# Chunk 0's x transposed by PE, first dt weights cast into their ring, and weight passes spread over more slots

## The diff under test

Chunk 0's x is no longer stored and read back transposed: TensorE transposes the four normalised tiles (eight parts "tr", each of four 128x128 matmuls against the identity), and ScalarE copies them to `xqF`. The first two tiles of dt weights are cast by GpSimd's transfers straight into the ring `wF` and stored to memory from there; the casts of dt tiles 2 and 3 and of the first z weights follow without the waits that they had. The 128 passes over the gate and up weights go over 304 slots instead of 240, with seven buffers instead of six, and with three from slot 244 on, where the memory of the others is needed; their loads are put earlier (11 slots ahead instead of 6) and their stores later. Chunk 1's x is loaded with a longer lead. Many stores and turning loads get one to three slots more before SyncE comes to them, and the z units and FFN units of stages 1 to 3 are spread more evenly.

```diff
@@ -68,8 +68,8 @@
...
 
-        nx = [0, 0, 3, 9, 2, 0, 0, 0, 0, 0, 0, 0, 9, 9, 0, 0]
-        nf = [8, 10, 6, 0, 8, 9, 9, 9, 9, 9, 9, 9, 1, 0, 8, 8]
+        nx = [0, 0, 3, 9, 2, 2, 2, 0, 2, 0, 2, 0, 2, 8, 0, 0]
+        nf = [8, 10, 6, 0, 8, 8, 8, 8, 8, 8, 8, 8, 8, 0, 8, 8]
         if ch == 1:
@@ -99,7 +99,8 @@
...
 def first_parts():
-    out = [(-50 + 2 * c, (("x", 0, c), 0)) for c in range(EC)]
+    out = [(BEGIN + 4 + 2 * tg + h, (("tr", tg, h), 0)) for tg in range(4) for h in range(2)]
+    out += [(-50 + 2 * c, (("x", 0, c), 0)) for c in range(EC)]
     out += [(-18 + s, q) for s, q in enumerate(dt_parts(0, 0))]
@@ -118,7 +119,7 @@
...
 STREAMS = [[], first_parts(), [], [(_t, (("ms", _m), 0)) for _m, _t in
-                                   ((0, 72), (1, 136), (2, SL + 150))]]
+                                   ((0, 88), (1, 164), (2, SL + 150))]]
 for _ch in range(NCH):
@@ -222,10 +223,10 @@
...
     if _key[0] == "dt":
-        put("sp", _t + 1, "wstore", _key)
-        put("sp", _t + 3, "wturn", _key)
+        put("sp", _t + (2 if _t > 0 else 1), "wstore", _key)
+        put("sp", _t + (6 if _t > 0 else 3), "wturn", _key)
     elif _key[0] == "z":
-        put("sp", _t + 1, "zstore", _key)
+        put("sp", _t + 3, "zstore", _key)
     elif _key[0] == "bc":
@@ -247,8 +248,8 @@
...
                 put("dve", _t2 + 6, "ln2c", _p, 2 * _h + i)
-                put("sp", _t2 + 7, "iqstore", _p, 2 * _h + i)
-            put("sp", _t + 13, "iqturn", _p, _h)
+                put("sp", _t2 + 8, "iqstore", _p, 2 * _h + i)
+            put("sp", _t + 15, "iqturn", _p, _h)
     elif _key[0] == "d":
@@ -265,18 +266,18 @@
...
             put("dve", _t + 5 + 2 * i, "q2", _p, 2 * _h + i)
-            put("sp", _t + 6 + 2 * i, "q2store", _p, 2 * _h + i)
-        put("sp", _t + 10, "q2turn", _p, _h, 0)
-        put("sp", _t + 10, "q2turn", _p, _h, 1)
+            put("sp", _t + 7 + 2 * i, "q2store", _p, 2 * _h + i)
+        put("sp", _t + 13, "q2turn", _p, _h, 0)
+        put("sp", _t + 13, "q2turn", _p, _h, 1)
 
...
 for _tg in range(4, 8):
-    XT.append(("n", _tg, 8 * (_tg - 4) + 2, 8 * (_tg - 4) + 7))
+    XT.append(("n", _tg, 6 * (_tg - 4) + 1, 6 * (_tg - 4) + 9))
 for _tg in range(8, 16):
-    XT.append(("n", _tg, (_tg - 6) * N + 2, (_tg - 6) * N + 7))
+    XT.append(("n", _tg, (_tg - 6) * N + 2, (_tg - 6) * N + 10))
 for _p in range(NCH):
@@ -295,8 +296,8 @@
...
         put("dve", _t2 + (1 if _tg < 4 else 3), "ln1", _tg)
-        put("sp", _t2 + (2 if _tg < 4 else 4), "xnstore", _tg)
-put("sp", BEGIN + 12, "xnturn", 0)
+        if _tg >= 4:
+            put("sp", _t2 + 5, "xnstore", _tg)
 put("sp", 36, "xnturn", 1)
@@ -305,14 +306,29 @@
...
                                       for j in range(32)]):
-    PREP.append((_pass, _m, _j, _i * 15 // 8 + 6))
+    PREP.append((_pass, _m, _j, _i * 19 // 8 + 6))
 for _i, (_pass, _m, _j) in enumerate([(a, 2, j) for a in ("abs", "tern")
...
 NP0 = 128
-RP = 6
+RP = 7
+PBUF, PCOUNT, PBEFORE = [], [], []
 for _i, (_pass, _m, _j, _t) in enumerate(PREP):
-    put("sp", _t - (6 if _i < NP0 else 2), "pload", _i)
+    if _i >= NP0:
+        PBUF.append(RP + (_i - NP0) % 3)
+    else:
+        PBUF.append(_i % RP if _t < SL - 12 else 4 + _i % 3)
+    _same = [j for j in range(_i) if PBUF[j] == PBUF[_i]]
+    PCOUNT.append(len(_same) + 1)
+    PBEFORE.append(_same[-1] if _same else None)
+for _i, (_pass, _m, _j, _t) in enumerate(PREP):
+    _free = -10**6
+    if PBEFORE[_i] is not None:
+        _q = PREP[PBEFORE[_i]]
+        _free = _q[3] + (0 if _q[0] == "abs" else 2 if PBEFORE[_i] < NP0 else 1)
+    _t0 = max(_t - (11 if _i < NP0 else 4), _free + 1, 0)
+    assert _t0 < _t, (_i, _t0, _t)
+    put("sp", _t0, "pload", _i)
     if _pass == "abs":
@@ -320,7 +336,7 @@
...
         put("act", _t + (2 if _i < NP0 else 1), "sign", _i)
-        put("sp", _t + (3 if _i < NP0 else 2), "pstore", _i)
+        put("sp", _t + (5 if _i < NP0 else 3), "pstore", _i)
 
@@ -337,29 +353,35 @@
...
                if w[0] == "ln2c"])
+
+
+def nb_value(n):
+
+    return 16 * (n // 2 - 1)
+
+
 NB_TERN = sum(t < PREP[NP0][3] for t, _, _ in NB)
...
 NBUSE = {(k, i): n for n, (_, k, i) in enumerate(NB)}
-NB_TERN = sum(t < PREP[NP0 + 32][3] for t, _, _ in NB)
-assert all(t < PREP[NP0 + 32][3] or t > PREP[-1][3] + 2 for t, _, _ in NB)
 LN = {w[1:]: n for n, w in enumerate(
...
     for _g in range(4):
-        _t = (_p + 1) * SL + _g + 3
+        _t = (_p + 1) * SL + (_g + 3 if _g < 3 else 10)
         put("sp", _t, "yload", _p, _g)
...
     put("pool", _k * N + N + 3, "gate", _k)
-    put("sp", _k * N + N + 4, "ystore", _k)
+    put("sp", _k * N + N + 7, "ystore", _k)
     put("sp", _k * N + N - 2, "zload", _k)
...
 CASTS = ([(BEGIN + i, "x", i) for i in range(8)]
-         + [(BEGIN + 8, "dt", 0), (-8, "z", 0), (-1, "dt", 1)]
+         + [(BEGIN + 8, "first", 0), (BEGIN + 9, "first", 1),
+            (BEGIN + 10, "dt", 1), (BEGIN + 11, "z", 0)]
          + sorted([(32 * j - 62, "dt", j) for j in range(2, 8)]
@@ -400,12 +422,17 @@
...
         _t = max(NEED[_w] - _lead, BEGIN + 20)
+        if _w[0:2] == ("wdt", 0) and _w[2] < 2:
+            assert _i == _w[2]
+            put("sp", -3 + _i, "firststore", _i)
+            continue
         if _w[1] == 0 and _w[0] in ("wdt", "wz"):
...
         if _i >= _size:
-            _t = max(_t, DONE[RING[_r][_i - _size]][0] + 1)
+            _done = DONE[RING[_r][_i - _size]][0]
+            _t = max(_t, _done + (3 if NEED[_w] - _done > 8 else 1))
         assert _t < NEED[_w], (_w, _t, NEED[_w])
@@ -643,11 +671,10 @@
...
                 n = NBUSE["n", tg]
-                sp.wait_ge(s_nbst[n % 2], 16 * (n // 2 + 1))
+                sp.wait_ge(s_nbst[n % 2], nb_value(n))
             if ch > 1:
                 sp.wait_ge(s_part, part_value(("z", ch - 1, EC - 1)))
-            dst = xqF if ch == 0 else xnF
-            sp.dma_start(out=dst[:, :], in_=xn_s[ch].rearrange("d t j -> (d t) j"),
+            sp.dma_start(out=xnF[:, :], in_=xn_s[ch].rearrange("d t j -> (d t) j"),
                          transpose=True).then_inc(s_xnF, 16)
@@ -655,6 +682,8 @@
...
                     sp.wait_ge(s_part, DONE[RING["F"][i - RF]][1])
+                    if i - RF < 2:
+                        sp.wait_ge(s_wdst, 32)
                 dst = blk(wF, i % RF, 2048)
@@ -691,6 +720,11 @@
...
 
+        def first_store(i):
+            sp.wait_ge(s_first[i], 16)
+            sp.dma_start(out=wdt_s[i * 128:i * 128 + 128, :], in_=blk(wF, i, 2048)
+                         ).then_inc(s_wdst, 16)
+
         def w_store(key):
@@ -740,10 +774,6 @@
...
                     sp.wait_ge(s_part, part_value(("d", p - 1, 0, 1)))
-                else:
-                    for s in s_pst0:
-                        sp.wait_ge(s, 16 * 16)
-                    sp.wait_ge(s_psgn, 64)
             for s in s_ybst:
@@ -812,28 +842,24 @@
...
             m, j = PREP[i][1:3]
-            if i < NP0:
-                if i == 0:
-                    sp.wait_ge(s_wxst, 64)
-                    sp.wait_ge(s_part, part_value(("x", 0, EC - 1)))
-                s, before = s_pl0[i % RP], i - RP
-            else:
-                n = i - NP0
-                if n == 0:
-                    sp.wait_ge(s_ln2, 4)
-                    for s in s_x1st:
-                        sp.wait_ge(s, 32)
-                    for b, s in enumerate(s_nbst):
-                        sp.wait_ge(s, 16 * ((NB_TERN + 1 - b) // 2))
-                s, before = s_pl1[n % 3], i - 3 if n >= 3 else -1
-            if before >= 0 and PREP[before][0] == "abs":
+            if i == 0:
+                sp.wait_ge(s_wxst, 64)
+                sp.wait_ge(s_part, part_value(("x", 0, EC - 1)))
+            elif i == NP0:
+                sp.wait_ge(s_ln2, 4)
+                for s in s_x1st:
+                    sp.wait_ge(s, 32)
+                for b, s in enumerate(s_nbst):
+                    sp.wait_ge(s, nb_value(NB_TERN - 1 - (NB_TERN + 1 + b) % 2))
+            before = PBEFORE[i]
+            if before is not None and PREP[before][0] == "abs":
                 sp.wait_ge(s_pabs, abs_value(before))
-            elif before >= 0:
+            elif before is not None:
                 sp.wait_ge(s_psgn, tern_index(before) + 1)
...
                          in_=w_ffn[m][rows, j % 4 * 1024:j % 4 * 1024 + 1024]
-                         ).then_inc(s, 16)
+                         ).then_inc(s_pl[PBUF[i]], 16)
 
@@ -903,9 +931,11 @@
...
                     gp.wait_ge(s, 16)
-            elif (kind, j) in (("z", 0), ("dt", 1)):
-                gp.wait_ge(s_wt[0 if kind == "z" else 1], 16)
-            if i >= 3:
+            elif (kind, j) == ("dt", 2):
+                gp.wait_ge(s_wt[1], 16)
+            if i >= 3 and CASTS[i - 3][1] == "first":
+                gp.wait_ge(s_first[CASTS[i - 3][2]], 16)
+            elif i >= 3:
                 gp.wait_ge(s_cast[i - 3], 16)
@@ -913,6 +943,10 @@
...
```

(51 more changed lines are left out.)

## The program it belongs to

```python
# layer: x is (8, 2048, 1024); per core (2048, 1024)
x = x + mamba(layernorm(x))
x = x + ffn(layernorm(x))

def mamba(x):                                  # D_INNER 2048, STATE 16
    x_ssm, z = split(x @ W_in.T)
    B, C = x_ssm @ W_B.T, x_ssm @ W_C.T
    dt = softplus(x_ssm @ W_dt.T + b_dt)
    A = -exp(A_log)
    h = exp(min(dt * A, 20)) * h + dt * B * x_ssm     # scan over 2048 steps
    y = (einsum('bdn,bn->bd', h, C) + x_ssm * D) * silu(z)
    return y @ W_out.T * sigmoid(output_gate)

def weight_quant(w):                           # ternary
    scale = 1.0 / clip(mean(abs(w)), 1e-05)
    return clip(round(w * scale), -1.0, 1.0) / scale
def act_quant(x):
    scale = 127.0 / clip(max(abs(x), axis=-1), 1e-05)
    return clip(round(x * scale), -128.0, 127.0) / scale
def bitlinear(x, w): return act_quant(x) @ weight_quant(w).T
def ffn(x): return bitlinear(silu(bitlinear(x, w_gate)) * bitlinear(x, w_up), w_down)
```

## Where the time went without the edit

| what | value |
|---|---|
| median of 3 runs | 2627.1 us (2601.86 to 2688.89) |
| the profiled execution | 2616.47 us, span of its slowest core 2614.9 us |
| spans of the eight cores | 2569.4 to 2614.9 us |
| PE, DVE, ACT, POOL busy | 73%, 72%, 56%, 50% of the span |
| mean DMA rate | 187 GB/s |

### Its profile

The page is one execution under the profiler, slowest core; times in us unless marked ns, Lnnn a source line. Parts: engine busy times, 40 slices in busy tenths (PEclk is TensorE's granted clock), DMA queues, the critical chain, the costliest instruction groups (busy, mean ns, idle before and its releaser), DMA issues.

```text
span 2614.9 us, 33625 instructions; the slowest of 8 cores (2569.4 to 2614.9 us)
## 1 busy us (share of the span) xinstructions
PE 1904.5 (73%) x8639; PEld 880.9 (34%) x8790; DVE 1871.7 (72%) x2048; ACT 1466.4 (56%) x2417; POOL 1306.3 (50%) x1117
## 2 busy tenths in 40 slices
PE   0715766564668877666889878978877889686987
PEld 0202322221224433332444433434433444242433
DVE  1216767775899887677688899976889999853440
ACT  0317777786855578676645566766444667420530
POOL 1025656554677655444566655755666666740000
PEclk9756678786879998888999999999988999798999
DMA  8388999999865567988666545663665464557577
GB/s 157 81 184 226 247 244 244 244 224 231 253 181 173 154 182 247 227 242 218 157 208 215 170 119 144 177 151 118 203 194 149 117 160 136 131 172 246 164 203 189
DMA packets 426602, 489.20 MB, mean 187 GB/s; under 512 B 284208, under 2 KB 329648, under 8 KB 425904
## 3 DMA queue, kind: packets, MB, share of 16 engines
q1 hardware_dynamic: 423360, 465.93, 62.9%
q0 software_dynamic: 3056, 21.10, 5.8%
HBM read 390.48 MB, written 100.79 MB: 188 GB/s over the span
## 4 chain that ended last, share of the span: by engine, by line
PE 33%; DMA 21%; DVE 15%; issue 9%; ACT 9%; SPq 7%; DVEq 4%; POOL 2%; ACTq 0%; POOLq 0%
DVE H_t L1290 9%; PE ps L1399 9%; PE ps L1420 7%; PE ps L1373 4%; PE u_ps L1446 4%; PE ps L1409 4%; PE ps L1360 3%; PE y_ps L1431 3%; DMA w_s<-wv 3%; ACT a_t L966 3%; DMA pf<-w_u 3%; SPq L793 3%; DMA xt<-x 2%; DMA xn_s<-nb 2%; DMA xt<-w_d 2%
## 5 line engine op out<-in xcount | busy, mean ns | idle before, releaser
L933 POOL TENSOR_TENSOR hc<-H_t,Cb 128x512 bf16<-128x512 f32 x1024 | 1217.7, 1195 | 849.5 <-DVE H_t L1290 840.7
L1290 DVE TENSOR_TENSOR_SCAN H_t<-a_t,h_state,u_ps 128x512 f32<-128x512 f32 x1024 | 1251.8, 1263 | 133.8 <-PE u_ps L1446 96.1
L966 ACT ACTIVATE a_t<-dtb,A_all 128x512 f32<-128x512 bf16 x1024 | 679.9, 712 | 182.5 <-DVE H_t L1290 182.0
L1446 PE MATMUL u_ps<-diag,wT 128*128 128x256 bf16 x2048 | 347.5, 298 | 389.6 <-DVE H_t L1290 382.1
L1399 PE MATMUL ps<-wF,xqF 128*128 128x512 fp8e4 x2048 | 503.2, 400 | 66.3 <-ACT gu L1012 57.8
L1446 PEld LDWEIGHTS u_ps<-diag,wT 128*128 128x128 bf16 x2048 | 198.9, 104 | 600.3 <-issue 513.5
L1431 PE MATMUL y_ps<-hc,ident 128*128 128x512 bf16 x936 | 312.6, 411 | 92.2 <-POOL hc L933 78.5
L1399 PEld LDWEIGHTS ps<-wF,xqF 128*128 128x128 bf16 x2048 | 207.7, 102 | 311.4 <-issue 119.4
L960 ACT COPY h_state<-H_t 128x2 f32<-128x2 f32 x384 | 72.3, 188 | 356.9 <-DVE H_t L1290 355.8
L1360 PE MATMUL ps<-xs,wF 128*128 128x512 bf16 x994 | 250.5, 395 | 3.2 <-ACT xs L996 1.1
L1420 PE MATMUL ps<-wF,q2F 128*128 128x512 fp8e4 x1024 | 242.3, 389 | 14.1 <-DVE xt L1205 7.4
(11 more groups left out here) (90 smaller groups left out, 1264.1 us busy)
## 6 DMA issues: line engine op xcount, KB each, us to landing
wF<-wq_s SPq DMA_DIRECT2D x192, 512.0 KB, 4.3
wF<-wdt_s SPq DMA_DIRECT2D x64, 512.0 KB, 5.8
pf<-w_g SPq DMA_DIRECT2D x64, 512.0 KB, 8.4
pf<-w_u SPq DMA_DIRECT2D x64, 512.0 KB, 7.8
wF<-wout_s SPq DMA_DIRECT2D x64, 512.0 KB, 4.7
wI<-win_s SPq DMA_DIRECT2D x112, 256.0 KB, 5.0
xt<-w_d SPq DMA_DIRECT2D x43, 512.0 KB, 6.0
q_s<-gu SPq DMA_DIRECT2D x16, 1024.0 KB, 8.0
```

Source lines behind the costliest of these rows:

```text
L933: gp.tensor_tensor(blk(hc, t % RC), blk(H_t, t % RH), blk(Cb, t % N), ALU.mult).then_inc(s_hc, 1)
L966: sc.activation(blk(a_t, tau % RA), blk(dtb, k % 3), ACTF.Exp, scale=A_all[:, tau % SL:tau % SL + 1]).then_inc(s_exp, 1)
L1290: ve.tensor_tensor_scan(blk(H_t, tau % RH), blk(a_t, tau % RA), u_tile(tau), h_state[:, at:at + 1], ALU.mult, ALU.add).then_inc(s_scan, 1)
L1446: m = te.matmul(u_ps[:, at:at + 256], blk(wT[k % 3], b, 128), diag[:, dg:dg + 256], start=True, stop=True)
```

## Measured

The kernel now needs 3.2% less time.

The changed kernel takes 2524.65 us (median of 4), and its ratio to the kernel before on the same chip is 0.9684, with a 95% interval of 0.965 to 0.9718: 3.2% faster, some 83 us. Some executions fall in a slower state, at a lower granted clock; the medians in us include them, while the ratios, and every price in us that is worked out from a ratio, leave them out. The profiled execution took 2527.37 us; its slowest core is core 2, with a span of 2525.8 us, and the eight cores lie between 2461.3 and 2525.8 us.

What follows compares the result with a forecast made beforehand. Before the first scan, it took the kernel to be bound by the way of chunk 0's x through memory and a transposing load. Its terms, 45 + 20 + 20 = 85 us off 2627, gave about 2540 us, range 2480 to 2600.

Steps and rivals of the forecast that it cites:

- The start: Before the first scan: with PE transposes x waits only for its weights, ends near 50 us; worth about 45 us.
- The hole behind the first scans: From 118 to 187 us, only 7 scans: earlier dt cast and longer lead of chunk 1's load win 20 us.
- Passes and stores: From 187 to 740 us: passes over 304 slots free some 60 us, next stage gets them; 20 net with later stores.
- The three-buffer stretch: Behind slot 244, three buffers serve the passes: if 25 passes wait 3 us each, 75 us come back, time about 2615.

## Looking back

### Why the prediction was right, and where its sum was off

The change made the kernel 3.2% faster (ratio 0.9684, 0.965 to 0.9718; 2524.65 us). **The main cause is the way of transfers through the prologue and the first stage: chunk 0's x no longer goes through memory, which starts the scans and the weight traffic behind them 32 us earlier; the first stage then has a tenth fewer bytes to move (92 MB and not 103 between scans 64 and 256) and a queue in which SyncE waits less.** Of 2617 us, the early start alone, put into the kernel before, is worth 32 us (0.9877, 0.9772 to 0.9982, so 5 to 60 us). The change also brings in a collision: a cast of dt weights now travels beside the transposing load of chunk 1's x. With that cast moved out of the way, spreading the passes over 304 slots is worth 30 us (0.968 without it, 0.9566 with it) and the later stores with the more even units 40 us (0.9717 without them). The collision takes about 31 us back by the times (0.9684 against 0.9566; 17 us in the traces' median spans). (Each in us of 2617: 32 from 0.0123, 30 from 0.0114, 40 from 0.0151, 31 from 0.0118; by the intervals of the two ratios the last three are good to some 12 us each.) 32 + 30 + 40 - 31 = 71 of some 83 us; the other 12 were not taken apart (the seventh buffer, the longer lead of the loads) and are no more than the prices leave open. Each of these prices was taken with the other parts in place.

- **The start, forecast at 45 us.** The step held in kind: as medians of the eight cores, x's matmuls began at 23.9 us instead of 61.7 and ended at 53.8 instead of 91.7, 38 us earlier; the forecast had taken 98 us from the slowest core. It had x wait for its weights and end near 50 us; but the last of these weights landed at 43.2 us on the slowest core, and TensorE ran x's matmuls there without a break for 30.3 us, so its own time set the end. dt's first tile was ready for its store 38 us earlier too (62.0 against 100.3 us), but SyncE issued that store only at 69.0 against 101.2 us, and the first scan came 32 us earlier (80.8 against 112.9 us). Those 6 us were lost in SyncE's list: on the slowest core the store of B and C held it from 62.6 to 66.6 us, and the weight load behind that waited for the cast of the first z weights, which the change had moved up and which landed at 67.9 us.
- **The hole behind the first scans, forecast at 20 us.** The first 32 scans took 92.4 us instead of 113.1, 21 us less. Of these, 18 came with the early start alone (95.3 us), without the longer lead of chunk 1's load that the forecast counted among its reasons. DVE still waited for chunk 1's x, 21.1 us instead of 33.6. The forecast gave no more than 20 us because casts would collide with the first stores. No cast was in flight during the slow store of dt's second tile (15.2 us on the slowest core). Chunk 1's x itself, though, travelled beside two casts, for 27.6 us there, and landed 1.1 to 2.2 us behind the second one on every core. No run moved those two casts, so that they cause the wait is not shown.
- **The lead stays, in the main.** With the start alone changed, scan 256 was still 45 us early, and the kernel ended 34 us early in the traces' median spans. The DMA engines had been 0.27 busy from 50 to 100 us; with the early start they were 0.91 busy there, so the traffic began earlier together with the scans.
- **Passes and stores, forecast at 20 us net.** This was the term that was too small. In the traces' medians the changed kernel won 38 us more from scan 32 to the end (91 of the span less 53 up to scan 32), collision included, and 61 with the cast moved out of its way (109 less 48). The part on the passes was right in kind: spreading them freed 43 us in the first stage, where the forecast had some 60, and the next stage paid 20. That stretch ran at 232 to 233 GB/s on the slowest cores whether the passes had 240 or 304 slots, and only the bytes changed. The stores got no sum of their own. With stores and units put back together, scans 64 to 256, where the units are the same in both, took 17 us longer (408.4 against 391.2 us): the DMA share there fell from 0.95 to 0.88, while SyncE stood waiting for stores (62.5 instead of 21.6 us for one kind of them) with loads behind them in its list. These 17 us are there only with the traffic thinned: with the passes on 240 slots the same scans took 434.5 us with the early stores of the kernel before and 434.7 us with the late ones and all other parts of the change. How the other 23 of their 40 us divide between stores and units was not tried.
- **The three-buffer stretch, the way to no gain, forecast at up to 75 us.** Between 620 and 790 us DVE waited 11.8 us before 28 passes, 0.4 us each and not 3. From 640 to 790 us the load of a weight tile landed in 7.0 us (median of 23), inside the four slots, some 8 us there, that the forecast had given it.
- **What the prediction did not see.** That the forecast of 2540 us came out so near the measured time was in part luck, since errors stood against each other: passes and stores won some 40 us more than forecast (61 against 20), and the collision of one cast with chunk 1's transposing load (23 us in these medians), together with the start's missing 13 us, took most of that back. With that cast ten slots earlier the kernel took 2504.82 us.

### What to carry to other kernels

Where the DMA engines stay busy at the same rate in both versions (here a share of 0.94 to 0.95 at 232 to 233 GB/s), time follows bytes: moving traffic into a stretch with a DMA share of 0.6 won 43 us and cost 20. A high share alone does not say so: beside the collision it was 1.25 at 76 GB/s. Where one queue issues all transfers in order, place each store so late that its data is there (with the more even units that was worth 40 us here), and look at what an earlier cast makes that queue wait for. A part can be worth more behind another: the later stores won 17 us in the first stage once its traffic was thinned, and, as far as the runs show, nothing there without. After a change in timing, list the issue times of all large transfers against before: one line that had grown from 4 to 46 us was worth more than 1%.

### What the runs showed of the hardware that was not expected

A large transposing load (chunk 1's x, 512x1024 bf16, issued by SyncE) and a casting transfer of GpSimd's queue, memory to memory, that overlap cost far more time than their bytes. In the changed kernel the cast was issued about 2 us after the load: the issue of the load held SyncE for 26.6 to 46.5 us on the eight cores, the cast landed in 24 to 56 us, where the same cast took 12 to 18 us in all other kernels of this study, and on the slowest core the DMA engines were counted as busy (1.25) while they moved 76 GB/s. The issue of that load on the slowest core, before and after (start us, us), with the cast and the time of both to landing after (the last figure of its line, us):

```profile
...
259.09 4.03 SPq L650 DMA_TRANSPOSE xnF<-xn_s  x1
...
```
```profile
...
173.25 46.46 SPq L677 DMA_TRANSPOSE xnF<-xn_s  x1
...
175.19 0.55 POOL L957 DMA_DIRECT2D wdt_s<-w_dt  x1
...
```
```profile
...
wdt_s<-w_dt POOLq DMA_DIRECT2D x1, 1024.0 KB, 56.1
...
xnF<-xn_s SPq DMA_TRANSPOSE x1, 58.5
...
```

It grows with the overlap: where the cast had landed 5.6 us or more ahead of the load, the issue took 3.6 to 8.9 us; where it was issued 2 to 11 us ahead and landed 3 to 15 us behind the load's start, 9.6 to 19.3 us; where it was issued 1.5 to 2.8 us behind the load, 26.6 to 46.5 us. In all 24 traces of a core in which the two overlapped, the load landed after the cast: 5.2 to 9.3 us after it where the cast had been issued first, and there the cast kept its usual time; 0.2 to 2.4 us after it where the load had been issued first, and there both were slow. Why, the traces don't show. The Trainium skill (DMA: Bandwidth & Descriptors, Rules for kernel authors) says that a transpose next to ordinary DMAs "needs nothing". That stands there as a rule about what must be serialised; for the time, the runs here show that keeping such a cast apart is worth about 1%.

Ordinary loads are slow beside a cast as well, and that in the kernel before too. Of the 512 KB loads of weight tiles for the passes, issued between the first scan and scan 256 (all cores), those issued with no cast in flight landed in 7.1 us before and 7.9 us after (medians of 810 and 683), those issued during a cast in 19.3 and 23.1 us (medians of 214 and 181). Only the cast beside the transposing load was moved, so what the others cost the kernel is not shown.

TensorE's transposes were cheap: eight of 128x128 took 1.01 us and a copy of half a tile 0.57 to 0.59 us on ScalarE. The Trainium skill (VectorE: DVE Perf Modes, The three transpose paths) gives 390 ns for one on TensorE; in a row of eight, the trace here has 126 ns each.
